# Two-layer graph network: the sums' addition moved behind the one-hots in the vector engine's order, and more filler matmuls at the start

## The chip, the cores and the metric

One core of a Trainium2 chip runs the whole program. The metric is the device time of one execution in microseconds (us); lower is better. The engines are named as in the profile: PE (TensorE matmul) and PEld (its weight load), DVE (VectorE), ACT (ScalarE), POOL (GpSimd), SP (SyncE, here only a DMA queue).

## The reference

The graph has N = 3125 nodes of 64 features and 103,125 directed edges, sorted by target node `dst`. Cut to what matters:

```python
x_t  = leaky(x @ W1n + b1n) @ W2n + b2n            # node MLP, 3125 x 64
e_t  = leaky(edge_attr @ W1e + b1e) @ W2e + b2e    # edge MLP, 103125 x 64
agg  = segment_sum(x_t[src] * e_t * dp_scale, dst)
x1   = layernorm(x + layernorm(x + agg * res_w) * gamma + beta)   # first layer
msum = segment_sum(x1[src], dst); deg = segment_sum(1, dst)
lin  = concat([x1, msum / max(deg, 1)]) @ W.T + b                  # second layer
out  = layernorm(x1 + lin)
```

## The kernel before

**Start.** The node MLP is computed for 25 blocks of 128 nodes in 7 chunks (`node_hidden`, L851: a 128x512 matmul per chunk; `node_rows`, L861), and its rows are written to the table `xt_table` in HBM, each with a row of the identity behind it. PE begins with `WARM` = 4 filler matmuls (L846) whose result nobody reads. Then it waits for the first part of the transposed node rows (`first_loaded`), computes chunks 0 and 1, waits for the second part (`second_loaded`), and goes on with chunks 2 and 3 and the rows of chunks 0 and 1.

**Main loop.** The edges are worked through in 202 groups of 512 (4 tiles of 128). A ring of 4 buffers holds the gathered rows. For a group g:

- POOL issues 4 indirect DMAs (L601) that fetch `xt_table[src]` for the 4 tiles. It may begin with group g when the messages and the counts of group g-4 are done (`msgs_done`, `a_done`).
- PE runs, in this order in step g: `edge_rows(g+1)` (L893 bias, L897 second edge layer; it waits until the sums of group g-1 are added, `s_added`), `hidden(g+2)` (L885), `sums(g)` (L919: the messages by the one-hot of their target; it waits for `msgs_done`), `adjacency(g)` (L912: how often each source block meets each target of the window; it waits for `a_added` of group g-1), and then whatever work on whole nodes is due: a job `near` (L963, second layer products) or `draw` (L979).
- DVE runs, in step g: `messages(g)` (L1198), `one_hots(g+1)` (L1242 four times, L1243), then extras that only some steps have, then `add_windows(g)`: it loads the window's base (L1260), adds the sums from PSUM to `aggT` (L1251, waits for `s_done`), and adds the counts to the matrix `A` (L1257, waits for `a_done`).
- ACT evaluates the edge activations (L712, L713) and copies keys (L696).

The extras on DVE are: `near_add` (L1388 or L1398, takes up a finished PE job of the step before), `find_nodes` (L1204) and `masks` (L1215, 5 instructions per step in 5 steps in a row), `find_low`, `low_hots`, and the stages of the layer norms of a node batch (`residual`, `spread`, `mix`, `x1_scaled`, `part_rest`, `part_last`: L1300 to L1360).

18 of the groups (every tenth from group 14) are not gathered by POOL but **drawn**: DVE makes masks of the source nodes in steps g-9 to g-5, PE multiplies them with a split table in SBUF (L979, 25 matmuls for each of 4 tiles) in steps g-5 to g-2, and DVE sums the parts (L1398). The order of the instructions on each engine is written out by hand; the semaphores named above hold them together. At the end come the last node batch and the last products.

Of the kernel before, what the change touches and what calls it, by code (L numbers as in the profile page):

```python
# [15 lines left out]
P = 128  # L16
# [4 lines left out]
SLOTS = 2  # L21
RING = 4
SPAN = 20
WARM = 4
WINDOW = 448
PAD_DST = 1 << 14
RUN = 128
# [13 lines left out]
def gnn_kernel(nc, n_edges, x_nat, x_t, src_cols, src_rows, dst_rows, dst_cols, ea_t, W1n_two, W2n_b1n, b2n, W1e, b1e, W2e, b2e,  # L41
               res_w, dp_scale, gamma, beta, W1_t, b1, out):
    N, D = out.shape
# [82 lines left out]
    with ExitStack() as ctx:  # L126
# [22 lines left out]
        base_i = shared[D:D + 1, 0:GROUPS].bitcast(I32)  # L149
# [293 lines left out]
        def last_of(g):  # L443
            return isinstance(g, int) and g == GROUPS - 1
# [396 lines left out]
        def _(pe):  # L841

            pe.wait_ge(zeroed, 1)
            ones = msg[:, :, :, :].rearrange("p s k c -> p (s k c)")
            for _ in range(WARM):
                nc.tensor.matmul(ps[:, 7, 0:2 * P], ones[:, 0:P], ones[:, 0:2 * P], start=True, stop=True)  # L846

            def node_hidden(c):
                b0, nb = CHUNKS[c]
                h = b0 // HALF  # L850
                nc.tensor.matmul(ps[:, c, 0:nb * P], w1n_sb[h * D:(h + 1) * D, :],  # L851
                                 xT[h * D:(h + 1) * D, (b0 - h * HALF) * P:(b0 - h * HALF + nb) * P], start=True,
                                 stop=True).then_inc(node_h, 1)
# [11 lines left out]
            pe.wait_ge(first_loaded, 16 * 2)  # L865
            node_hidden(0)
            node_hidden(1)
            pe.wait_ge(second_loaded, 16)
            for c in range(2, CH + 2, 2):
                for d in range(c, min(c + 2, CH)):  # L870
# [209 lines left out]
        def _(dve):  # L1080
# [172 lines left out]
            def add_counts(g, base):  # L1253
                dve.wait_ge(a_done, g + 1)
                wait_from(dve, a_added, g)
                win = A[:, :, bass.ds(base, SPAN)]
                nc.vector.tensor_tensor(win, ps_a.rearrange("p (b s) -> p b s", s=SPAN), win, ALU.add).then_inc(a_added, 1)  # L1257

            def add_windows(g, sl):
                base = dve.value_load(base_i[0:1, bass.ds(g, 1)], min_val=0, max_val=N - 1)  # L1260
                if last_of(g):
                    add_counts(g, base)
                    add_sums(g, sl, base)
                else:
                    add_sums(g, sl, base)
                    add_counts(g, base)

            def g_window_sums(layer, g, sl):
                dve.wait_ge(g_key_ready[layer], g + 1)
                for w in range(NWIN):  # L1270
# [148 lines left out]
            with dve.If(fast0 == 1):  # L1419

                fast = True
                one_hots(0, 0)

                def step(g, j, turn):
                    messages(g, j, turn)
                    if exists(g + 1):
                        one_hots(g + 1, (j + 1) % SLOTS)
                    if isinstance(g, int) and g == 0:
                        dve.wait_ge(a_zero, 3)
                    for z, c in CLEARS:  # L1430
                        if isinstance(g, int) and g == z + 2:
                            dve.wait_ge(a_zero, 3 + c - CLEARED + 1)
                    if isinstance(g, int) and g == RING - 1:
                        weights()
                    if isinstance(g, int):
                        for c in near_at(g - 1):
                            near_add(c)
                        for n in drawn_at(g + 9):
                            find_nodes(n)
                        for m in range(MASKS_EACH):  # L1440
                            for n in drawn_at(g + 9 - m):
                                masks(n, m * MASKS_EACH, (m + 1) * MASKS_EACH)
                        for n in drawn_at(g + 2):
                            find_low(n)
                        for n in drawn_at(g + 1):
                            low_hots(n)
                    for n in stage_of(g, 8):
                        part_rest(n)
                    for n in stage_of(g, 9):
                        part_last(n)  # L1450
                    for n in stage_of(g, 1):
                        residual(n)
                    for n in stage_of(g, 2):
                        spread(n, 0)
                    for n in stage_of(g, 3):
                        mix(n)
                    for n in stage_of(g, 4):
                        spread(n, 1)
                    for n in stage_of(g, 5):
                        x1_scaled(n)  # L1460
                    add_windows(g, j % SLOTS)

                walk(dve, step)
                dve.wait_ge(a_added, GROUPS)
                dve.wait_ge(s_added, GROUPS)
                node_stages(NB - 1)
                f = 0
                for n, (_, _, upto) in enumerate(PIECES):
                    while f < upto:
                        last_add(f)  # L1470
                        f += 1
                    if n >= 2:
                        fin_scale(n - 2)
                fin_scale(len(PIECES) - 2)
                fin_scale(len(PIECES) - 1)
# [97 lines left out]
```

## Time and profile before

| what | us |
|---|---|
| median of 3 runs | 1013.08 |
| lowest, highest of the 3 runs | 1008.29, 1014.81 |
| the profiled execution, its device time | 1004.45 |
| its span in the profile | 1002.6 |
| mean granted TensorE clock in it | 0.956 of 2.4 GHz |

The profiled execution is one more execution of the same program. Its busy shares are PE 89%, POOL 73%, DVE 73%, PEld 71%, ACT 26%. A busy share counts an instruction from its start to its end; the gap between two DMA issues of POOL is not counted.

### The profile page before, as it was taken

Reading aid. Unit: us, or ns where it says so; the run is one execution under the profiler, and the core shown is the slowest. Engines: PE = TensorE matmul, PEld = TensorE weight load, DVE = VectorE, ACT = ScalarE, POOL = GpSimd, SP = SyncE. Lnnn points to the kernel's source line nnn. Section 1 sums busy time; section 2 is a strip of 40 time slices with the busy share of each in tenths; the row PEclk is TensorE's granted clock in tenths of the full one; section 3 lists DMA queues with packets and bytes.
Section 4 is the critical chain, followed back from the end, with each engine's and each line's share of the span. In section 5 each row is a group of like instructions: output and inputs, shape, how many; then the busy total and the mean of one; then the engine's idle time right before and its main releaser. Section 6 shows DMA issues by size and latency. Waiting matters only on the chain.

```text
span 1002.6 us, 26156 instructions
## 1 busy us (share of the span) xinstructions
PE 889.7 (89%) x8897; PEld 716.7 (71%) x8897; DVE 732.5 (73%) x2599; ACT 258.1 (26%) x757; POOL 728.2 (73%) x746
## 2 busy tenths in 40 slices
PE   6789797989997989979898999879999989998896
PEld 4567585768776777858676887767887868776675
DVE  5776867686875778675878687686868886866765
ACT  3221321222231313231222222222212231222214
POOL 3777777776777777777777677777777777777760
PEclk9879999979999999998999999998999999999998
DMA  7332332322232323232232243232323223222221
GB/s 172 78 78 68 75 77 70 85 63 72 62 78 67 84 67 81 68 76 68 75 84 69 73 118 81 68 79 67 74 65 82 70 76 81 59 75 67 69 53 37
DMA packets 118443, 75.43 MB, mean 75 GB/s; under 512 B 78165, under 2 KB 105941, under 8 KB 118309
## 3 DMA queue, kind: packets, MB, share of 16 engines
q0 software_dynamic: 23488, 48.15, 18.3%
q1 hardware_dynamic: 91333, 24.26, 10.6%
q10 hardware_dynamic: 3488, 1.31, 0.5%
q8 instruction: 75, 1.23, 0.5%
q14 instruction: 59, 0.48, 0.2%
HBM read 69.97 MB, written 2.44 MB: 72 GB/s over the span
## 4 chain that ended last, share of the span: by engine, by line
PE 59%; POOL 12%; DVE 12%; issue 10%; DMA 4%; DVEq 1%; ACT 1%; POOLq 0%; SPq 0%
PE ps L979 15%; PE ps L897 14%; POOL xg L601 12%; PE ps L912 11%; PE ps L919 6%; PE ps L885 6%; PE ps L963 4%; DVE oh_key L1242 3%; PE ps L893 3%; DVE A L1215 2%; DMA xg<-xt_table,idx 2%; DVE msg L1198 1%; ACT fin_sq L730 1%; PE ps L861 1%; DMA w1n_sb<-W1n_two 1%
## 5 line engine op out<-in xcount | busy, mean ns | idle before, releaser
L601 POOL DMA_INDIRECT xg<-xt_table,idx x734 | 722.1, 984 | 243.6 <-issue 208.7
L712 ACT ACTIVATE hT<-ps,cols 128x256 f32<-128x256 f32 x202 | 95.6, 473 | 636.0 <-PE ps L885 631.9
L1242 DVE TENSOR_SCALAR oh_key<-iota_k,keyf 128x500 bf16<-128x500 f16 x808 | 245.5, 365 | 1.2 <-ACT keyf L696 1.2
L897 PE MATMUL ps<-w2e_bd,hT 128*128 128x128 f32 x1616 | 243.9, 296 | 0.0
L897 PEld LDWEIGHTS ps<-w2e_bd,hT 128*128 128x128 f32 x1616 | 204.3, 199 | 26.0 <-issue 2.0
L912 PE MATMUL ps<-oh_key,xg 128*128 128x500 bf16 x736 | 190.7, 382 | 1.0 <-DVE A L1257 1.0
L1257 DVE TENSOR_TENSOR A<-ps,A 128x500 f32 x202 | 136.2, 674 | 69.3 <-PE ps L912 67.1
L979 PE MATMUL ps<-A 128*128 128x192 bf16 x1800 | 169.1, 254 | 8.3 <-DVE A L1215 8.2
L979 PEld LDWEIGHTS ps<-A 128*128 128x128 bf16 x1800 | 155.8, 101 | 26.1 <-DVE A L1215 15.0
L919 PEld LDWEIGHTS ps<-oh_rel,msg 128*65 128x65 f32 x1616 | 126.6, 145 | 20.7 <-DVE msg L1198 20.5
L919 PE MATMUL ps<-oh_rel,msg 128*65 128x20 f32 x1616 | 126.3, 214 | 16.9 <-DVE msg L1198 16.8
L885 PE MATMUL ps<-ea,w1e_bd 128*128 128x128 f32 x808 | 129.2, 285 | 9.0 <-DVE shared L1154 9.0
L1198 DVE TENSOR_TENSOR msg<-ps,xg 128x256 f32<-128x256 f32 x184 | 76.7, 417 | 77.5 <-DMA xg<-xt_table,idx 34.3
L885 PEld LDWEIGHTS ps<-ea,w1e_bd 128*128 128x128 f32 x808 | 112.0, 201 | 9.1 <-issue 9.1
L893 PE MATMUL ps<-shared,ones_row 3*128 3x256 bf16 x202 | 56.3, 279 | 64.5 <-DVE blocks L1251 60.3
L1215 DVE TENSOR_SCALAR A<-A 128x512 bf16<-128x512 int16 x450 | 108.1, 303 | 0.6
L893 PEld LDWEIGHTS ps<-shared,ones_row 3*128 3x128 bf16 x202 | 18.4, 91 | 119.0 <-issue 116.5
L1251 DVE TENSOR_TENSOR blocks<-ps,blocks 65x20 f32 x202 | 34.2, 169 | 88.0 <-PE ps L919 69.2
L912 PEld LDWEIGHTS ps<-oh_key,xg 128*128 128x128 bf16 x736 | 65.2, 106 | 45.8 <-issue 5.1
L713 ACT ACTIVATE hT<-ps,cols 128x256 f32<-128x256 f32 x202 | 94.2, 466 | 0.0
L963 PEld LDWEIGHTS ps<-blocks,A 128*128 128x128 bf16 (+1 forms) x1875 | 61.1, 99 | 10.8 <-issue 1.7
L963 PE MATMUL ps<-blocks,A 128*128 128x64 bf16 (+1 forms) x1875 | 62.9, 194 | 0.6 <-issue 0.4
(109 smaller groups left out, 411.8 us busy)
## 6 DMA issues: line engine op xcount, KB each, us to landing
ea<-ea_t SPq DMA_DIRECT2D x202, 64.0 KB
xg<-xt_table,idx POOLq DMA_INDIRECT x734
A<-src_rows SPq DMA_DIRECT2D x18, 256.0 KB
idx<-src_cols SPq DMA_DIRECT2D x202, 2.0 KB
xt_table<-ident_h ACTq DMA_DIRECT2D x1, 800.0 KB, 11.0
xt_table<-xt_sb SPq DMA_DIRECT2D x6, 128.0 KB, 2.0
A<-A SPq DMA_DIRECT2D x2, 384.0 KB
out<-acc SPq DMA_DIRECT2D x5, 128.0 KB
```

Of the source, the lines that this page charges most:

```text
L601: nc.gpsimd.indirect_dma_start(out=rows[:, j, k, :], out_offset=None, in_=table[:, :], in_offset=bass.IndirectOffsetOnAxis(ap=index[:, j, ...
L712: nc.scalar.activation(hT[:, s, 0, :, :], z, ACT.Relu, bias=b1e_up[:, 0:1], scale=1.0 - SLOPE)
L885: mm = nc.tensor.matmul(ps_h[sl][:, a * P:(a + 1) * P], w1e_bd[:, a, :], ea[:, j, :], start=True, stop=True)
L893: nc.tensor.matmul(ps_e[sl], ones_row[:, :], b2e_rows.rearrange("a k d -> a (k d)"), start=True, stop=False)
L897: mm = nc.tensor.matmul(ps_e[sl][:, a * P:(a + 1) * P], hT[:, sl, part, a, :], w2e_bd[:, :], start=False, stop=(a == 1 and part == 1))
L912: mm = nc.tensor.matmul(ps_a, hot, oh_key[:, sl, k, :], start=(k == 0), stop=(k == TILES - 1))
L919: mm = nc.tensor.matmul(ps_s[sl], msg[:, sl, k, :], oh_rel[:, sl, k, :], start=(k == 0), stop=(k == TILES - 1))
L963: mm = nc.tensor.matmul(ps[0:m, bank, (d - d0) * D:(d - d0 + 1) * D], A[:, hb, d * P:d * P + m], blocks[:, hb, k * D // 2:(k + 1) * D // 2 ...
L979: mm = nc.tensor.matmul(ps[:, 5 + c % 2, 0:PARTS * D], mask_of(n, hb)[:, k * P:(k + 1) * P], table_rows(n, hb), start=(hb == 0), stop=(hb ...
L1215: ins = nc.vector.tensor_scalar(mask_of(n, hb).rearrange("p (a e) -> p a e", a=2), node_of(n), float(P * hb), None, ALU.is_equal)
L1242: nc.vector.tensor_scalar(oh_key[:, sl, k, :], iota_k[:, 0:KEYS], kf[:, KEY, k:k + 1], None, ALU.is_equal)
L1257: nc.vector.tensor_tensor(win, ps_a.rearrange("p (b s) -> p b s", s=SPAN), win, ALU.add).then_inc(a_added, 1)
```

## The change

Three constants and two places differ. On PE, `WARM` goes from 4 to 8, and 4 more filler matmuls of the same kind (`KEEP`) are put between chunk 1 and the wait for `second_loaded`. On DVE, `add_windows` is dissolved: the base is loaded and the sums are added directly behind `one_hots(g+1)`, ahead of all extras; the counts are added where they were, behind the extras. Steps without extras keep their order, and the very last group still adds its counts first.

```diff
-WARM = 4
+WARM = 8
+KEEP = 4
...
-            for _ in range(WARM):
-                nc.tensor.matmul(ps[:, 7, 0:2 * P], ones[:, 0:P], ones[:, 0:2 * P], start=True, stop=True)
+            def warm(count):
+                for _ in range(count):
+                    nc.tensor.matmul(ps[:, 7, 0:2 * P], ones[:, 0:P], ones[:, 0:2 * P], start=True, stop=True)
+
+            warm(WARM)
...
             node_hidden(0)
             node_hidden(1)
+            warm(KEEP)
             pe.wait_ge(second_loaded, 16)
...
                     if isinstance(g, int) and g == 0:
                         dve.wait_ge(a_zero, 3)
+                    base = dve.value_load(base_i[0:1, bass.ds(g, 1)], min_val=0, max_val=N - 1)
+                    if not last_of(g):
+                        add_sums(g, j % SLOTS, base)
                     for z, c in CLEARS:
...
                         x1_scaled(n)
-                    add_windows(g, j % SLOTS)
+                    add_counts(g, base)
+                    if last_of(g):
+                        add_sums(g, j % SLOTS, base)
```

DVE, a step with masks and one layer-norm stage (L1309). `oh_key`, `oh_rel` are the one-hots, `blocks` holds the sums, `A<-ps` is the counts' addition. Before:

```order
L1242 TENSOR_SCALAR oh_key<-iota_k,keyf 128x500 [waits s_done,a_done,keyf_ready]
L1242 TENSOR_SCALAR oh_key<-iota_k,keyf 128x500 x3
L1243 TENSOR_TENSOR oh_rel<-cols,keyf 128x80
L1215 TENSOR_SCALAR A<-A 128x512 [waits near_done,node_found]
L1215 TENSOR_SCALAR A<-A 128x512 x4
L1309 TENSOR_REDUCE stat<-tmp 128x4 [waits squared]
L1260 TENSOR_LOAD shared
L1260 ISA x2
L1251 ISA [waits s_added,s_done]
L1251 TENSOR_TENSOR blocks<-ps,blocks 65x20
L1257 ISA [waits a_added,a_done]
L1257 TENSOR_TENSOR A<-ps,A 128x25x20
```

The same step after the change:

```order
L1248 TENSOR_SCALAR oh_key<-iota_k,keyf 128x500 [waits s_done,a_done,keyf_ready]
L1248 TENSOR_SCALAR oh_key<-iota_k,keyf 128x500 x3
L1249 TENSOR_TENSOR oh_rel<-cols,keyf 128x80
L1427 TENSOR_LOAD shared
L1427 ISA x2
L1257 ISA [waits s_added,s_done]
L1257 TENSOR_TENSOR blocks<-ps,blocks 65x20
L1221 TENSOR_SCALAR A<-A 128x512 [waits near_done,node_found]
L1221 TENSOR_SCALAR A<-A 128x512 x4
L1306 TENSOR_REDUCE stat<-tmp 128x4 [waits squared]
L1263 ISA [waits a_added,a_done]
L1263 TENSOR_TENSOR A<-ps,A 128x25x20
```

The wait for `s_done` and the sums' addition have moved past the masks and the stage; these now stand behind that wait. No instruction was added or removed.

PE, the start of the program. Before:

```order
L846 MATMUL ps<-msg 128x256 [waits zeroed]
L846 MATMUL ps<-msg 128x256 x3
L851 MATMUL ps<-xT,w1n_sb 128x512 [waits first_loaded]
L851 MATMUL ps<-xT,w1n_sb 128x512
L851 MATMUL ps<-xT,w1n_sb 128x512 [waits second_loaded]
L851 MATMUL ps<-xT,w1n_sb 128x512
L861 MATMUL ps<-w2n_sb,hidT 128x64 [waits node_act,bias_loaded]
```

After:

```order
L849 MATMUL ps<-msg 128x256 [waits zeroed]
L849 MATMUL ps<-msg 128x256 x7
L856 MATMUL ps<-xT,w1n_sb 128x512 [waits first_loaded]
L856 MATMUL ps<-xT,w1n_sb 128x512
L849 MATMUL ps<-msg 128x256 x4
L856 MATMUL ps<-xT,w1n_sb 128x512 [waits second_loaded]
L856 MATMUL ps<-xT,w1n_sb 128x512
L866 MATMUL ps<-w2n_sb,hidT 128x64 [waits node_act,bias_loaded]
```

Eight fillers stand ahead of the first node chunk instead of four, and four stand between chunks 1 and 2, ahead of the wait for the second part.

## Rows read from the trace of the kernel before

**Rows 1.** The page's head: the span, and the chain that ended last by engine.

```profile
span 1002.6 us, 26156 instructions
...
PE 59%; POOL 12%; DVE 12%; issue 10%; DMA 4%; DVEq 1%; ACT 1%; POOLq 0%; SPq 0%
```

**Rows 2.** Waits by engine: who waited for whom; us in total, times, longest.

```profile
PE ps L893 <- DVE blocks L1251: 60.3, 57, 3.4
PE ps L919 <- DVE msg L1198: 16.8, 18, 2.5
...
DVE blocks L1251 <- PE ps L919: 69.2, 64, 1.9
...
POOL xg L601 <- issue: 208.7, 679, 1.8
POOL xg L601 <- PE ps L912: 15.5, 39, 2.6
...
POOL xg L601 <- DVE msg L1198: 4.5, 14, 0.5
```

**Rows 3.** Costliest groups: xcount, busy us and mean ns, idle before and releaser.

```profile
L601 POOL DMA_INDIRECT xg<-xt_table,idx x734 | 722.1, 984 | 243.6 <-issue 208.7
```

**Rows 4.** Single lines: ns min/median/max, first and last start in us.

```profile
L601 POOL DMA_INDIRECT xg<-xt_table,idx x734: 938/944/2774, 21.5 to 971.6; - x184
L1215 DVE TENSOR_SCALAR A<-A x450: 270/280/486, 57.8 to 874.3; 128x512 bf16<-128x512 int16 x150
```

**Rows 5.** Stretches of 10 us: busy of PE, PEld, DVE, ACT, POOL; clock, DMA, GB/s.

```profile
0.00:10.00 10.00, 7.10 (x16) 3.62 (x16) 1.62 (x8) 2.82 (x5) 6.06 (x12) 1.00 0.82 206
160.00:170.00 10.00, 6.80 (x52) 4.58 (x50) 6.81 (x27) 2.07 (x6) 7.56 (x9) 1.00 0.25 65
230.00:240.00 10.00, 10.00 (x95) 8.34 (x94) 5.17 (x19) 2.31 (x8) 5.67 (x6) 1.00 0.19 48
390.00:400.00 10.00, 8.45 (x87) 6.90 (x88) 10.00 (x36) 2.35 (x8) 7.63 (x8) 1.00 0.26 68
```

**Rows 6.** POOL's timeline: start us, duration us, [idle before, releaser].

```profile
231.36 0.95 POOL L601 DMA_INDIRECT xg<-xt_table,idx  x1 [0.30 <-issue]
234.89 0.94 POOL L601 DMA_INDIRECT xg<-xt_table,idx  x1 [2.58 <-PE ps L912]
...
344.78 1.44 POOL L601 DMA_INDIRECT xg<-xt_table,idx  x1 [0.30 <-issue]
346.52 1.55 POOL L601 DMA_INDIRECT xg<-xt_table,idx  x1 [0.30 <-issue]
```

**Rows 7.** DVE's timeline, a mask step (group 68).

```profile
344.66 0.40 DVE L1198 TENSOR_TENSOR msg<-ps,xg 128x256 f32<-128x256 f32 x1
344.99 1.10 DVE L1242 TENSOR_SCALAR oh_key<-iota_k,keyf 128x500 bf16<-128x500 f16 x4
346.02 0.22 DVE L1243 TENSOR_TENSOR oh_rel<-cols,keyf 128x80 f32<-128x80 f32 x1
346.18 1.08 DVE L1215 TENSOR_SCALAR A<-A 128x512 bf16<-128x512 int16 x5
347.19 0.16 DVE L1251 TENSOR_TENSOR blocks<-ps,blocks 65x20 f32 x1
347.52 0.68 DVE L1257 TENSOR_TENSOR A<-ps,A 128x500 f32 x1 [0.17 <-PE ps L912]
348.11 0.41 DVE L1198 TENSOR_TENSOR msg<-ps,xg 128x256 f32<-128x256 f32 x1
```

**Rows 8.** PE's timeline at the start.

```profile
2.04 3.78 PE L846 MATMUL ps<-msg 128*128 128x256 f32 x8 [2.04 <-DVE cols L1094]
6.68 3.78 PE L851 MATMUL ps<-xT,w1n_sb 64*128 64x512 f32 x8 [0.86 <-DMA w1n_sb<-W1n_two]
10.47 2.10 PE L861 MATMUL ps<-w2n_sb,hidT 128*128 128x64 f32 x16
12.50 1.13 PE L851 MATMUL ps<-xT,w1n_sb 64*128 64x512 f32 x4
```

More of the change, by code:

```diff
@@ L1257, in add_counts @@
                 nc.vector.tensor_tensor(win, ps_a.rearrange("p (b s) -> p b s", s=SPAN), win, ALU.add).then_inc(a_added, 1)
[L1259 to L1266, printed above, removed]
             def g_window_sums(layer, g, sl):
```

## The prediction

> **What bounds the kernel now.** I read the chain that ended last first, and it misleads. PE has 59% of it and POOL 12% [rows 1], and among the waits PE loses 60.3 us in 57 places to the sums' addition of DVE [rows 2]. That is just the wait which the change attacks, and 60.3 of 1002.6 us would be 6%. So the second view is POOL's own line. POOL issues 734 gathers, the first at 21.5 us, the last at 971.6 us [rows 4]; with that one's 0.94 us it works over 951.0 us. Its busy time is 722.1 us [rows 3]. Between two gathers lies a gap of 208.7/679 = 0.307 us that no other engine causes [rows 2]; 733 of them are 225.0 us. Busy time and these gaps make 947.1 us, so about 3.9 us of POOL's whole working time is waiting for anybody. The other count agrees: 15.5 us behind PE's counts in 39 gaps and 4.5 us behind DVE's messages in 14 gaps [rows 2], less 53 x 0.307 = 16.3 us that those gaps have anyway, leaves 3.7 us. The longest single one is 2.58 us at 234.89 [rows 6].
>
> So POOL sets the pace: a gathered group takes 4 x (0.944 + 0.307) = 5.0 us. PE's waits are mostly the room it has beside that. The stretches show three kinds of phase [rows 5]. From 160 to 170 us PE is busy 6.80 of 10 us, at the full clock, and POOL 7.56, which with the gaps is all it can do. From 230 to 240 us, in the draws, PE is busy all 10 us and POOL only 5.67; this is where the 2.58 us was lost. From 390 to 400 us, in a mask phase, DVE is busy 10.00 of 10 us and PE 8.45.
>
> The second cost inside POOL is the gathers' own length: the median is 944 ns, the mean 984 ns [rows 3, 4]. Over 734 gathers that is 29 us more than at the median. The two long ones at 344.78 (1.44 us) and 346.52 (1.55 us) [rows 6] lie beside DVE's one-hots from 344.99 and its masks from 346.18 to 347.26 [rows 7].
>
> **The change, part by part: DVE's order.** In a mask step DVE runs from message to message in 348.11 - 344.66 = 3.45 us with next to no pause [rows 7]: message, one-hots, masks, the sums' addition, then the counts'. The change adds no instruction and takes none away, so where DVE is full the step still lasts 3.45 us. PE may begin the next edge rows earlier by the masks' 1.01 us (346.18 to 347.19), but its next `sums` needs the next message, which DVE gives no earlier. The wait at L893 shrinks and the one at L919, now 16.8 us [rows 2], grows by nearly as much. I book 0 for the wait itself. In the draw phases PE is full, and an earlier release gives it nothing either. What can be won is that PE enters a draw phase less late, and so holds up POOL less: at most 3.9 us. I take 2, since the waits of POOL fall where PE is busy without a pause and only the lateness it brings along can go. The bounds are 3.9 us won and 4 us lost. The loss is this: DVE waits for `sums` 69.2 us in 64 places [rows 2], and an extra that stood ahead of this wait and ran while PE was still at work now stands behind it. It is hidden by `adjacency` only as far as that lasts, and the counts, and the next message with them, come later. I bound it by one more loss of POOL like the longest, 2.58 us, and half of another.
>
> The base is loaded earlier and its register is held over the extras; that load ran ahead of DVE's arithmetic before and I book 0. What covers it is the one-hots' 1.10 us [rows 7]; without this cover a load could cost a part of one-hots' time in each step with extras, still under the 5.0 us that POOL needs.
>
> **The start.** Before, four fillers take 2.04 to 5.82 us, the node chunks 0 to 3 run from 6.68 to 10.46 in 3.78 us, and the rows of chunk 0 start at 10.47 [rows 8]. The clock column says 1.00 for these first 10 us [rows 5], but the durations do not: two chunks take 1.13 us at 12.50 and four took 3.78 us at 6.68 [rows 8], 1.89 us for two. So the first ten microseconds ran at the lower level, 1.2 GHz, and the later ones at 2.4. Eight fillers at the lower level reach from 2.04 to about 9.2 us (3.4 to 3.8 us for each four), 2.5 us past the start of chunk 0. Before, the clock rose near 10.5 us, behind a stretch with a pause of 0.86 us in it; if the fillers, without a pause from 2.04 on, lift it three microseconds earlier, at 7.5, they end near 8.2. Chunks 0 and 1 then take 1.1 us instead of 1.9, four fillers more 1.8 us (half of 3.4 to 3.8), chunks 2 and 3 another 1.1: the rows of chunk 0 start near 12.0 instead of 10.47. The second part of the node rows was no real wait, since the chunks ran on without a pause in PE's line [rows 8]; the four fillers there cover little and cost their time. From 10.47 on PE ran at 2.4 GHz already, so nothing is won behind. The first gather and the group flags hang on these rows, and I book +1.5 us. Bounds: if the clock rises no earlier than before, +3 us; if in other executions the unchanged kernel is still slow in its first rows, whose 2.10 us [rows 8] would be 4.2, the change saves up to 2 us there.
>
> The Trainium skill, "TensorE: Matmul & The Clock Gate", part 1 on the clock gate, says that the number of slow matmuls at a start differs from one execution to the next of the same kernel. By that the start's term is a different one in each execution, within the same bounds.
>
> **The sum.** On the profiled execution: 1004.45 + 1.5 - 2 = 1004.0 us. This execution is 3.8 us under the lowest of the three timed ones and 8.6 under their median. The mean of all four is 1010.2, and the sum's 0.5 less gives 1009.7. I round it down to **1009 us**, because the slower executions may hold more of the waits that can go.
>
> **The rivals.** *The gathers change their length.* The order of DVE's work against POOL's is shifted in the 90 mask steps (450 masks, 5 in each [rows 4]). Both signs are open.
>
> Slower: the gather at 346.52 started 0.34 us into the masks and took 1.55 us, 0.61 more than the median; after the change the masks start later by the addition's 0.16 us [rows 7] and by what DVE waits for PE's sums. If in the steady phase a gather now starts early in the masks, each block of masks may cost 0.61 us; from 17 more hits of 90 on it is 10 us. With 35 more it is 21 us and the time is 1030 us. For it speaks that DVE and POOL keep a fixed distance wherever POOL sets the pace, so that a bad distance repeats; against it, that 0.16 us is little.
>
> Faster: the addition now stands between one-hots and masks. If what holds the gathers is the unbroken run of the two, some of the 29 us go; half of them gives 994 us. For it speaks the pair of long gathers over just this run; against it, that gathers which start within the masks stay blocked.
>
> The Trainium skill, "SBUF - State Buffer", section "Who interferes with whom", says that a tensor_scalar in a two-port mode takes the port pair that VectorE and GpSimd share for the whole instruction and that the other engine is blocked until it ends, with descriptor writing among what is blocked. By that rule masks and one-hots could both block, and a PSUM addition would not, so the rule speaks for both rivals; the two rows above are what this trace shows of it.
>
> *PE was the bound after all.* Then the 60.3 us fall away and time goes to 950 us. POOL's count of 3.9 us excludes that, unless PE's lateness makes the gathers long.
>
> *The extras lose their cover.* POOL is held up at some draws by 2.58 us more; four such places give +10 us, 1018 us. The clock belongs here: from 160 to 170 us it was 1.00 with PE busy 6.80 us, and every fall of it before a draw makes PE late.
>
> **How the numbers follow.** POOL still sets the pace: 0.62, 1001 to 1014 us. Shorter gathers: 0.18, 988 to 1002. Longer gathers: 0.11, 1014 to 1035. Lost cover: 0.07, 1012 to 1022. PE the bound: 0.02. The forecast lies 4.1 us below the median of before, and the medians of a few executions scatter by about 5 us, so about 1% is what such a measurement can tell from no change. Faster by over 1% (under 1002.9): the shorter gathers and a piece of the first case, 0.21. Slower by over 1% (above 1023.2): 0.09 from longer gathers, 0.02 from the rest, 0.11. Within 1%: 0.68. The range leaves out half of the shorter gathers and most of the longer ones: 995 to 1020 us.
>
> **What the profile after would show.** Right: POOL's wait behind L912 and the messages together under 20 us, its working time again about 945 to 955 us; PE's wait for the sums' addition well under 60.3 us and its wait for the messages well above 16.8 us; the mask step near 3.45 us; the rows of chunk 0 starting at 11 to 13 us. Wrong: a mean gather under 965 or over 1005 ns, which is 15 us either way; PE's two waits falling together while POOL's working time shrinks.

## The result: 1.7% slower

The median of the changed kernel is 1028.89 us (1027.01 to 1032.38, 4 runs) against 1010.68 us (1006.51 to 1014.81, 4 runs) for the kernel before: ratio 1.0169, 95% interval 1.0127 to 1.021. An execution more than 1.5% above the fastest of its kernel is left out of every ratio here. The forecast was 1009 us in a range of 995 to 1020. The profiled execution took 1030.76 us, 26.3 more than that of before; the medians differ by 18.2 us. Everything read from a profile below, counts included, is of one execution of each kernel, and that of before, 1004.45 us, lies below all four timed ones above.

In the profile of the changed kernel line numbers are shifted: gathers L602, bias of the edge rows L899 (before L893), second edge layer L903, counts on PE L918 (L912), sums on PE L925 (L919), messages L1204, masks L1221, one-hots L1248, the sums' addition L1257 (L1251), the counts' addition L1263. The page's head of it, the span and the chain by engine:

```profile
span 1029.0 us, 26188 instructions
...
PE 58%; POOL 14%; issue 13%; DVE 9%; DMA 3%; DVEq 1%; ACT 1%; POOLq 0%; SPq 0%
```

Its waits (who waited for whom, us in total, times, longest):

```profile
POOL xg L602 <- issue: 210.4, 686, 1.3
DVE blocks L1257 <- PE ps L925: 111.5, 85, 3.4
...
DVE msg L1204 <- issue: 77.5, 42, 4.4
PE ps L925 <- DVE msg L1204: 77.2, 51, 4.4
...
POOL xg L602 <- PE ps L918: 10.4, 34, 0.3
...
POOL xg L602 <- DVE msg L1204: 3.4, 11, 0.3
```

The wait that the change attacks is gone from the list: PE's 60.3 us behind the sums' addition [rows 2]. PE's wait for the messages, 16.8 us [rows 2], is now 77.2 us. Together the two were 77.1 us and are 77.2: the wait has moved. That the sums agree so closely, in executions 26 us apart, is partly chance. DVE in its turn waits for PE's sums 111.5 us instead of 69.2. POOL's real waits have gone: 10.4 + 3.4 us in 45 gaps is what 45 gaps of 0.307 us take anyway.

The time went into POOL's own line (the group of the page, and the single line with ns min/median/max and first and last start):

```profile
L602 POOL DMA_INDIRECT xg<-xt_table,idx x734 | 747.8, 1019 | 240.6 <-issue 210.4
```

```profile
L602 POOL DMA_INDIRECT xg<-xt_table,idx x734: 940/944/2902, 22.7 to 994.4; - x184
```

The median gather takes 944 ns as before, the mean 1019 instead of 984 [rows 3, 4]: 734 gathers are 25.7 us more. POOL works over 994.4 + 0.94 - 22.7 = 972.6 us (951.0 before), and that is its busy 747.8 plus 733 gaps of 0.307 us (225.0) to the last microsecond. The span's 26.4 us are the 21.6 of POOL's work, 1.2 us by which the first gather starts later (22.7 instead of 21.5), and 3.6 us at the end. There a run of 255 of PE's products took 10.54 us in this execution, the granted clock being 0.67 from 1010 to 1020 us, and 8.06 before, with the clock at 1.00 from 985 to 995 us. That is 2.5 of the 3.6 us. From PE's timeline, the change and then before:

```profile
1010.81 10.54 PE L969 MATMUL ps<-blocks,A 128*72 128x64 bf16 x255
```

```profile
986.84 8.06 PE L963 MATMUL ps<-blocks,A 128*72 128x64 bf16 x255
```

### The profile page after: what moved, and what is told of

Its sections match the earlier page's. It is cut to its first block, busy times and chain, and to the rows that moved or that the text cites. A ratio compares the mean times of both kernels' runs of the same rounds, so it can differ in the third digit from the quotient of the medians.

```text
span 1029.0 us, 26188 instructions
## 1 busy us (share of the span) xinstructions
PE 911.9 (89%) x8913; PEld 725.7 (71%) x8913; DVE 722.3 (70%) x2599; ACT 262.5 (26%) x757; POOL 753.9 (73%) x746
## 3 DMA queue, kind: packets, MB, share of 16 engines
q1 hardware_dynamic: 91333, 24.26, 10.4%
## 4 chain that ended last, share of the span: by engine, by line
PE 58%; POOL 14%; issue 13%; DVE 9%; DMA 3%; DVEq 1%; ACT 1%; POOLq 0%; SPq 0%
PE ps L985 14%; POOL xg L602 14%; PE ps L903 13%; PE ps L918 10%; PE ps L925 7%; PE ps L891 5%; PE ps L969 5%; DMA xg<-xt_table,idx 3%; PE ps L899 2%; DVE A L1221 2%; DVE msg L1204 2%; DVE oh_key L1248 1%; DVE A L1263 1%; PE ps L849 1%; DVEq L1427 1%
## 5 line engine op out<-in xcount | busy, mean ns | idle before, releaser
L602 POOL DMA_INDIRECT xg<-xt_table,idx x734 | 747.8, 1019 | 240.6 <-issue 210.4
L903 PE MATMUL ps<-w2e_bd,hT 128*128 128x128 f32 x1616 | 248.2, 300 | 0.0
L1248 DVE TENSOR_SCALAR oh_key<-iota_k,keyf 128x500 bf16<-128x500 f16 x808 | 244.8, 364 | 1.2 <-ACT keyf L697 1.2
L903 PEld LDWEIGHTS ps<-w2e_bd,hT 128*128 128x128 f32 x1616 | 208.2, 201 | 26.0 <-issue 3.1
L925 PE MATMUL ps<-oh_rel,msg 128*65 128x20 f32 x1616 | 129.9, 216 | 78.0 <-DVE msg L1204 77.2
L918 PE MATMUL ps<-oh_key,xg 128*128 128x500 bf16 x736 | 194.1, 387 | 1.0 <-DVE A L1263 1.0
L925 PEld LDWEIGHTS ps<-oh_rel,msg 128*65 128x65 f32 x1616 | 124.1, 145 | 91.7 <-DVE msg L1204 91.1
L985 PE MATMUL ps<-A 128*128 128x192 bf16 x1800 | 164.3, 249 | 10.6 <-DVE A L1221 10.5
L985 PEld LDWEIGHTS ps<-A 128*128 128x128 bf16 x1800 | 151.7, 99 | 28.5 <-DVE A L1221 18.2
L1204 DVE TENSOR_TENSOR msg<-ps,xg 128x256 f32<-128x256 f32 x184 | 76.8, 417 | 130.7 <-issue 77.5
L1263 DVE TENSOR_TENSOR A<-ps,A 128x500 f32 x202 | 135.8, 672 | 24.0 <-PE ps L918 20.4
L1257 DVE TENSOR_TENSOR blocks<-ps,blocks 65x20 f32 x202 | 34.4, 170 | 118.2 <-PE ps L925 111.5
L1221 DVE TENSOR_SCALAR A<-A 128x512 bf16<-128x512 int16 x450 | 102.5, 290 | 1.0 <-issue 0.3
L918 PEld LDWEIGHTS ps<-oh_key,xg 128*128 128x128 bf16 x736 | 65.9, 107 | 47.0 <-issue 7.3
L969 PEld LDWEIGHTS ps<-blocks,A 128*128 128x128 bf16 (+1 forms) x1875 | 64.2, 102 | 15.0 <-issue 9.3
L969 PE MATMUL ps<-blocks,A 128*128 128x64 bf16 (+1 forms) x1875 | 66.7, 197 | 2.0 <-issue 0.9
L899 PE MATMUL ps<-shared,ones_row 3*128 3x256 bf16 x202 | 57.5, 284 | 3.9 <-issue 3.1
L899 PEld LDWEIGHTS ps<-shared,ones_row 3*128 3x128 bf16 x202 | 18.4, 91 | 58.3 <-issue 55.0
```

Source lines behind the costliest of these rows:

```text
L602: nc.gpsimd.indirect_dma_start(out=rows[:, j, k, :], out_offset=None, in_=table[:, :], in_offset=bass.IndirectOffsetOnAxis(ap=index[:, j, ...
L899: nc.tensor.matmul(ps_e[sl], ones_row[:, :], b2e_rows.rearrange("a k d -> a (k d)"), start=True, stop=False)
L903: mm = nc.tensor.matmul(ps_e[sl][:, a * P:(a + 1) * P], hT[:, sl, part, a, :], w2e_bd[:, :], start=False, stop=(a == 1 and part == 1))
L918: mm = nc.tensor.matmul(ps_a, hot, oh_key[:, sl, k, :], start=(k == 0), stop=(k == TILES - 1))
L925: mm = nc.tensor.matmul(ps_s[sl], msg[:, sl, k, :], oh_rel[:, sl, k, :], start=(k == 0), stop=(k == TILES - 1))
L969: mm = nc.tensor.matmul(ps[0:m, bank, (d - d0) * D:(d - d0 + 1) * D], A[:, hb, d * P:d * P + m], blocks[:, hb, k * D // 2:(k + 1) * D // 2 ...
```

## Where the gathers get long

A block here is the five masks of one mask step (90 blocks); a hit is a block with a gather of more than 1.2 us that starts at most 1 us ahead of its first mask or within it. Counted in the trace, 15 of 90 blocks are hits before and 49 after. Beside the masks the gathers' time above 944 ns is 18.0 us before and 45.9 after; away from them it is 11.2 and 9.1. So all of the 25.7 us stands beside the masks. A hit in the changed kernel, DVE's timeline and then POOL's:

```profile
66.55 0.42 DVE L1204 TENSOR_TENSOR msg<-ps,xg 128x256 f32<-128x256 f32 x1
66.89 1.22 DVE L1248 TENSOR_SCALAR oh_key<-iota_k,keyf 128x500 bf16<-128x500 f16 x4
68.03 0.23 DVE L1249 TENSOR_TENSOR oh_rel<-cols,keyf 128x80 f32<-128x80 f32 x1
68.18 0.17 DVE L1257 TENSOR_TENSOR blocks<-ps,blocks 65x20 f32 x1
68.27 1.09 DVE L1221 TENSOR_SCALAR A<-A 128x512 bf16<-128x512 int16 x5
69.28 0.67 DVE L1263 TENSOR_TENSOR A<-ps,A 128x500 f32 x1
```

```profile
66.54 0.94 POOL L602 DMA_INDIRECT xg<-xt_table,idx  x1 [0.31 <-issue]
67.79 1.69 POOL L602 DMA_INDIRECT xg<-xt_table,idx  x1 [0.30 <-issue]
69.78 0.94 POOL L602 DMA_INDIRECT xg<-xt_table,idx  x1 [0.30 <-issue]
```

A gather at the same place before, 0.32 us ahead of the one-hots' end (71.99), kept its length, and the masks took longer:

```profile
72.07 1.26 DVE L1215 TENSOR_SCALAR A<-A 128x512 bf16<-128x512 int16 x5
```

```profile
71.67 0.94 POOL L601 DMA_INDIRECT xg<-xt_table,idx  x1 [0.30 <-issue]
```

In the changed kernel the gather at 67.79 starts 0.48 us ahead of the masks and ends at 69.48, 0.12 us behind the last mask's end (69.36). The long one at 344.78 in the kernel before ended in the same way, at 346.22 [rows 6], 0.13 us behind the one-hots' end at 346.09 [rows 7]. DVE's run of tensor_scalar holds the gather, and it ends when the run ends. The run is not held in turn: its five masks take 1.09 us. The median block took 1.21 us before. There are two main outcomes when the two engines meet. In one the gather takes 0.94 us and the block is stretched by 0.1 to 0.2 us, which costs POOL nothing; in the other the block takes 1.09 us and the gather mostly 0.55 to 1.95 us more, which costs POOL all of it. I call the first "POOL comes first" and the second "DVE comes first"; the traces show the durations and not who asked first. Blocks under 1.11 us: 19 of 90 before, 57 after.

Where the long gathers start tells two kinds of hit apart, by the first long gather of each block. Within the masks, 0.0 to 0.5 us behind their start: 12 hits before, 18 after. At 0.35 to 0.7 us ahead of them, as at 67.79: 0 before, 21 after. The rest is 3 and 10. So most of the 34 more hits are of the second kind.

The Trainium skill, "SBUF - State Buffer", section "Who interferes with whom", says of the port pair shared by VectorE and GpSimd that, where VectorE runs in a two-port mode, whoever issues first holds the pair for the whole instruction and the other is blocked fully. The trace agrees with the two outcomes, but the time for which POOL is held is not one instruction's: the 0.75 us at 67.79 are more than three of the five masks, which follow one another by some 0.20 us.

## The experiments

Each was timed against the kernel before on the same chip. The letters in the expectations: A, the masks meet the gathers worse; B, the extras behind the sums' addition lose their cover. C and K are defined where they come, and C is another theory in experiments 13 and 14 than in 1 and 2.

**1. DVE's order alone** (`WARM` 4 and no `KEEP`, with the new order).

```diff
-WARM = 8
-KEEP = 4
+WARM = 4
+KEEP = 0
```

> The change's order of DVE with the fillers of before (4, none behind chunk 1). Theory A (the masks now meet the gathers at a bad distance, so gathers get longer): nearly all of the loss stays, 1025 to 1029 us, gathers' mean near 1015 ns against 984 before. Theory B (extras behind the wait for the sums lose their cover, POOL is held up): also slow, but gathers' mean stays near 985 ns and POOL's waits behind the counts and messages grow. Theory C (the fillers delay the start and disturb the clock): 1010 us, as before.

1022.45 us (1018.96 to 1028.48), ratio 1.0122 (1.0032 to 1.0213). Mean gather 1009 ns, POOL's work 964.6 us (13.6 more than before), 49 hits. Theory A had put the time a little higher, at 1025 us or more. The loss is the order's. This profile also began late: its first gather starts at 28.5 us (see the last section), so its length can't be held against that of before as it stands.

**2. The fillers alone** (the order of before, `WARM` 8 and `KEEP` 4).

> DVE's order of before with the change's 8 and 4 fillers. Theories A and B: 1011 to 1013 us, the first gather 1.2 us later than in the profile of before (21.5 us) and nothing else. Theory C: 1020 us or more.

1008.26 us (1001.41 to 1019.22, 10 runs), ratio 0.9945 (0.9898 to 0.9991), mean gather 987 ns, 15 hits. Less than the 1011 us or more that all three theories had: the fillers cost nothing that can be measured. Of the 26.4 us in the profile they own the later first gather at most.

**3. Only the masks back ahead of the sums' addition.** Experiment 1 with `find_nodes` and `masks` moved ahead of `add_sums`; all other extras stay behind it.

```diff
 base = dve.value_load(...)
+if isinstance(g, int):
+    for n in drawn_at(g + 9):
+        find_nodes(n)
+    for m in range(MASKS_EACH):
+        for n in drawn_at(g + 9 - m):
+            masks(n, m * MASKS_EACH, (m + 1) * MASKS_EACH)
 if not last_of(g):
     add_sums(g, j % SLOTS, base)
 ...                # and gone from its place among the extras
```

> As dve_only, but find_nodes and the masks stand ahead of the sums' addition, directly behind the one-hots as before; all other extras stay behind it. Theory A: the masks are back at their old distance from the message, 1008 to 1014 us, gathers' mean 980 to 990 ns. Theory B: the layer-norm stages and the additions of finished products still stand behind the wait, so most of the loss stays, over 1020 us.

1000.96 us (998.14 to 1008.32, 10 runs), ratio 0.9937 (0.9898 to 0.9977): 0.6% under the kernel before, and below the 1008 to 1014 us that theory A had. Its gathers and two of its waits:

```profile
L602 POOL DMA_INDIRECT xg<-xt_table,idx x734 | 720.8, 982 | 241.0 <-issue 213.3
```

```profile
PE ps L899 <- DVE blocks L1257: 39.0, 43, 1.7
PE ps L925 <- DVE msg L1204: 29.7, 31, 2.5
...
POOL xg L602 <- PE ps L918: 10.7, 35, 0.3
```

The mean gather is back at 982 ns, 14 hits. The other extras stand behind the wait for `s_done` as in the changed kernel, and POOL loses nothing to them (0.3 us at the longest). B falls, and the loss is tied to the masks' place against the sums' addition. The window's base is loaded ahead of the masks here as in the changed kernel, so that load is not what costs. POOL's real waiting is gone here as well, and its work takes 947.6 us, 3.4 less than before: 1.3 us of that are shorter gathers (720.8 instead of 722.1), the other 2.1 less idle time between gathers, about the gain that the forecast had booked for the order.

**4. A pad in front of the masks in the new order** (experiment 1 with two reductions of 64 elements that wait for nothing, behind the sums' addition).

```diff
 for n in drawn_at(g + 9 - m):
+    filler(64)   # nc.vector.tensor_reduce(spare[:, i:i+1], gam_bc[:, 0:64], ...)
+    filler(64)
     masks(n, m * MASKS_EACH, (m + 1) * MASKS_EACH)
```

> As dve_only, with two reductions of 64 elements (nobody reads their results, about 0.15 us each) ahead of each block of five masks: the masks start 0.3 us later still. Theory A in its strong form (a gather that starts 0.48 us ahead of the masks is held, one that starts 0.7 us ahead is not): faster than dve_only in spite of 90 x 0.3 us more work on DVE, 1005 to 1018 us, gathers' mean under 1000 ns. Theory B or a general crowding of DVE: slower than dve_only, 1030 us or more.

1036.09 us, ratio 1.0263 (1.0182 to 1.0345), mean gather 1026 ns, 50 hits. The strong form of A is refuted: later masks meet the gathers no better. The time is where the expectation had put B or crowding on DVE, but the gathers, and not POOL's waits, are what grew: its work of 978.6 us is 752.9 us busy and 733 gaps.

**5, 6. Most masks left out, in either order.** One of the five masks of a step is computed for 16 of the 18 drawn groups; the other four are left out.

```diff
-for hb in range(h0, h1):
+for hb in range(h0, h1 if n in (0, MOVED.index(True)) else h0 + 1):
```

> dve_only's order (1022.5 us against 1009.3 of before), but for 16 of the 18 drawn groups only one mask of each block of five is written, the others are left from an earlier group (work left out). Theory A (long gathers come from the unbroken block of masks): gathers' mean falls from 1009 ns to under 960 ns, and the time to 985 to 998 us, equal to few_old_order within 1%. Theory B (extras behind the wait for the sums): the order still costs, few_new_order stays 8 us or more above few_old_order.

> The order of before with the same masks left out. Theory A: gathers' mean falls from 984 ns to about 955 ns, 985 to 998 us. Theory B: the same, since this order has its cover; few_new_order then lies well above it.

New order 990.13 us (0.9762 of before), old order 985.66 us (0.9713); the gathers in the new order, and in the old:

```profile
L602 POOL DMA_INDIRECT xg<-xt_table,idx x734 | 706.6, 963 | 245.9 <-issue 212.2
```

```profile
L601 POOL DMA_INDIRECT xg<-xt_table,idx x734 | 700.1, 954 | 248.1 <-issue 211.0
```

The excess over 944 ns, 48 us in experiment 1 and 29 before, falls to 14 and 7 us. The orders differ by 4.5 us instead of some 12, and the intervals of their ratios (0.9675 to 0.985 and 0.9627 to 0.9798) overlap, so this difference is not resolved. PE's wait for the messages is still 57.7 us in the new order, and POOL's work is 931.3 us there and 927.0 in the old one, a difference that the gathers' 6.5 us cover: the moved wait costs POOL nothing here; long gathers do.

**7. Short pauses between the masks** (experiment 1 with a 2-element reduction between every two of the five).

> dve_only with all masks, and between each two masks a reduction of 2 elements that nobody reads (4 per block, about 0.06 us each). Theory A, if what counts is that the block is unbroken (POOL gets in at the first pause): gathers' mean near 965 ns and 1000 to 1010 us. If what counts is any mask at all being under way, or if POOL can't use so short a pause: gathers as long as in dve_only or longer, 1022 to 1030 us. Theory B: 1025 us or more.

The ten runs lie in two groups: five from 1005.28 to 1018.00 us, for which the ratio is 0.9987 (0.9934 to 1.0041), and five from 1021.31 to 1024.02. The profile is of the longest, 1024.02, with a late start (first gather at 28.2 us); what the gathers did in the shorter ones isn't known. Even so hits fall in it from 49 to 29, against a mean gather of 999 ns where A had hoped for 965. A gather that starts at the first mask is 0.47 us longer instead of 0.92. The nine gathers that start 0.48 us ahead of the masks, with the addition and 0.16 us between, all keep 0.94 us, while gathers that start 0.2 us into the masks are up to 0.95 us longer, as in experiment 1. So at the place of 67.79 the unbroken run is what holds POOL, and pauses of 0.06 us free it; within the run they do so only in part.

**8. Both together**, experiment 3 with the fillers:

> masks_ahead (1001.0 us) with the change's 8 and 4 fillers: a candidate for the best version. The fillers alone gave 1008.3 against 1009.3 us. If the two add up, 1000 us; if the fillers only shift the start, 1001 to 1003 us.

1006.89 us, on a chip on which before took 1010.08; ratio 0.9943 (0.9902 to 0.9983), against 0.9937 without them: no difference, and not the 1000 us of two gains added up.

**9, 10. Masks one by one behind the one-hots**, in the order of experiment 3 and in that of before.

```diff
-def one_hots(g, sl):
+def one_hots(g, sl, between=iter(())):
     ...
+    next(between, None)   # one mask behind each one-hot
```

> masks_ahead (sums added behind the masks, 1001 us), but the five masks stand one by one behind the four one-hots and the fifth behind oh_rel; find_nodes goes ahead of them. Theory A with one-hots that don't hold POOL (in steps without masks the gathers beside them are at most 0.15 us long over the median): no more than one mask in a row, gathers' mean under 965 ns, 985 to 995 us. If the one-hots hold POOL as the masks do, the unbroken run is now 2 us: gathers' mean over 1000 ns and over 1015 us. Theory B: as masks_ahead, 1001 us.

> The kernel before with the same interleaving; the sums' addition stays behind all extras. Theory A: gathers' mean under 965 ns, 990 to 1000 us, a little slower than interleaved_new_order. Theory B: 1009 us.

Ratios 0.9933 (0.9893 to 0.9973) and 0.9934 (0.9891 to 0.9977). Medians of 1009.49 and 1004.05 us (before took 1013.66 on that chip), 26 and 17 hits, mean gathers of 997 and 973 ns where A had under 965: A's hope for short gathers failed in both. One-hots and masks are now one run of some 2.1 us, and the longest gather takes 3.08 us (2.77 before, 3.14 in experiment 3). No gain over experiment 3.

**11 to 14. How long must the pause be?** In the order of before, reductions that wait for nothing go between one-hots and masks. In order of length, not of time: one of 20 elements, one of 64, two and four of 64. The edit with one of 64:

```diff
 for n in drawn_at(g + 9 - m):
+    filler(64)
     masks(n, m * MASKS_EACH, (m + 1) * MASKS_EACH)
```

> The order of before, with one added reduction of 20 elements (about 0.07 us, waiting for nothing) between the one-hots and each block of masks: a pause of about 0.15 us there instead of 0.08, as long as the 0.16 us that the sums' addition makes in the changed order where it doesn't wait (35 of 41 such blocks had a long gather there; with a pause of about 0.21 us by a reduction of 64 elements 11 of 49 had one). A, the length of the pause alone decides: 35 or more of the 90 blocks with a gather above 1.2 us, mean gather 1000 to 1015 ns, time 1 to 2% above before. K, what fills the pause decides too (the sums' addition reads PSUM, the reduction SBUF) or its wait for PE: 15 to 22 blocks, mean gather 984 to 992 ns, time within 0.5% of before.

> The kernel before, with one reduction of 64 elements (about 0.15 us, no wait, nobody reads it) between the one-hots and each block of five masks; the sums' addition stays behind the extras. It puts the masks where the change puts them, without its order of waits. Theory A (the distance between gathers and masks is the cause): slow like the change, 1018 to 1028 us, gathers' mean 1005 to 1020 ns. Theory B (the order of the waits): 1010 us, gathers' mean 984 ns.

> The order of before, with two added reductions of 64 elements (about 0.26 us together, waiting for nothing) between the one-hots and each of the 90 blocks of masks, so that the pause between the last one-hot and the first mask grows from 0.08 to about 0.34 us, more than the 0.22 to 0.27 us of the two slow orders. A, the pause alone decides: as in the slow orders some 45 to 50 of the 90 blocks have a gather above 1.2 us beside them, masks at their full speed (blocks of 1.09 us instead of 1.21), mean gather 1005 to 1020 ns, time 1.2 to 2% above before. C, it needs the addition's wait for PE (with the pause uneven, and tied to PE): the masks' blocks stay stretched or at least no more than 25 of them have a long gather, mean gather 984 to 992 ns, time within 0.5% of before.

> As the run with two reductions, with four (about 0.5 us, pause about 0.6 us, total 0.5 us more DVE work in each of 90 mask steps, which POOL's 5.0 us a group covers except where DVE is full, as in the mask phases: up to 5 us of time by that alone). A, the pause alone decides: a gather that starts at the same place against the one-hots now starts 0.9 us ahead of the masks and is done with its port before them; either the long gathers fall again to 15 to 25 blocks (the narrow form of A, in which a distance of 0.3 to 0.5 us is bad), or they stay at 45 to 50 (the wide form, in which any pause that lets DVE's masks begin on their own is bad). C, the wait for PE decides: 15 to 25 blocks, mean gather 984 to 992 ns.

| kernel | median pause, one-hots' end to masks | hits of 90 | blocks under 1.11 us | mean gather, ns | ratio |
|---|---|---|---|---|---|
| before | 0.08 | 15 | 19 | 984 | 1 |
| masks ahead (3) | 0.07 | 14 | 15 | 982 | 0.9937 |
| one of 20 | 0.16 | 22 | 26 | 993 | 0.9996 |
| one of 64 | 0.21 | 19 | 32 | 988 | 1.0016 |
| two of 64 | 0.33 | 49 | 50 | 1010 | 1.0185 |
| four of 64 | 0.59 | 77 | 80 | 1051 | 1.0445 |
| DVE's order alone (1) | 0.22 | 49 | 62 | 1009 | 1.0122 |
| the change | 0.27 | 49 | 57 | 1019 | 1.0169 |
| new order, pad (4) | 0.44 | 50 | 60 | 1026 | 1.0263 |

The intervals: one of 20, 0.9958 to 1.0034; one of 64, 0.9976 to 1.0057; two, 1.0141 to 1.0228; four, 1.0387 to 1.0502. Against the expectations: one of 64 was to be as slow as the change by theory A, and was not; two came out as A, the pause alone, had it; with four, 77 hits are more than either form of A had.

With two reductions a loss as large as that of the change is there, in the old order and without any wait for PE in the pause: a later mask block alone suffices for such a loss. It also shows how small the lever is, 0.26 us of DVE time in each of 90 steps. POOL doesn't wait for DVE's longer steps: 17.1 us in 55 gaps behind PE's counts and DVE's messages is what 55 gaps take anyway (16.9). One of its hits, DVE and POOL:

```profile
67.44 0.23 DVE L1249 TENSOR_TENSOR oh_rel<-cols,keyf 128x80 f32<-128x80 f32 x1
67.60 0.33 DVE L1203 TENSOR_REDUCE spare<-gam_bc 128x1 f32<-128x64 f32 x2
67.85 1.08 DVE L1221 TENSOR_SCALAR A<-A 128x512 bf16<-128x512 int16 x5
```

```profile
68.19 1.56 POOL L603 DMA_INDIRECT xg<-xt_table,idx  x1 [0.30 <-PE ps L914]
```

The gather starts 0.34 us into the masks and is 0.62 us longer. All 37 gathers of that run which start 0.0 to 0.5 us into a block are long (by 0.55 to 0.95 us); the 36 which start 0.5 to 0.9 us into it are 0.08 us longer each. Before, 28 gathers started at +0.0 to +0.5, of which 12 were long, and 57 at +0.5 to +1.1, where it costs 0.08. So the block that comes 0.25 us later brings 9 more gathers into the bad stretch, and, what counts for more, a gather that starts there is now always long, where before 16 of 28 were not.

This is not the changed kernel over again. 37 of the 49 hits with two reductions have their long gather within the masks; in the changed kernel 18 have, and 21 have it at the place of 67.79, where with two reductions only 3 have. The loss is alike and its make-up isn't.

**What the short pauses leave open.** With 0.16 and 0.21 us by a reduction no time is lost that can be measured, while in the changed kernel 35 of the 41 blocks with a pause of 0.12 to 0.18 us are hits, and in experiment 1 32 of 40. It isn't the distance. In the run with the short reduction gathers start 0.48 us ahead of the masks with a pause of 0.16 us, as at 67.79 above; DVE and POOL of one such place:

```profile
73.09 1.17 DVE L1248 TENSOR_SCALAR oh_key<-iota_k,keyf 128x500 bf16<-128x500 f16 x4
74.19 0.23 DVE L1249 TENSOR_TENSOR oh_rel<-cols,keyf 128x80 f32<-128x80 f32 x1
74.34 0.16 DVE L1203 TENSOR_REDUCE spare<-gam_bc 128x1 f32<-128x20 f32 x1
74.42 1.18 DVE L1221 TENSOR_SCALAR A<-A 128x512 bf16<-128x512 int16 x5
```

```profile
73.94 0.94 POOL L603 DMA_INDIRECT xg<-xt_table,idx  x1 [0.30 <-issue]
```

The gather keeps its 0.94 us and the masks are stretched to 1.18. Of the gathers at this place (0.32 to 0.36 us ahead of the one-hots' end, pause 0.15 to 0.16 us) 3 of 25 are hits here, 16 of 16 in the changed kernel and 21 of 21 in experiment 1. The run as a whole came out as K had it, at the edge of its ranges (22 hits, 993 ns). So K holds for this part: at one distance and with one pause, what stands in the pause decides. There it is an addition that reads PSUM, with an instruction ahead of it that looks at semaphores even when it needn't wait; here a reduction that reads SBUF and waits for nothing. The two differences weren't parted: a wait-free instruction that reads PSUM, and a reduction behind a wait that is already met, weren't tried. Why the addition lets DVE in first stays open, and with it the cause of the larger part of the added hits.

## Why the prediction was wrong, by its steps

- **POOL sets the pace: right.** Its working time is busy time plus gaps to the microsecond in the changed kernel and to within 8 us in every kernel run, and the move of 60 us from one PE wait to another cost POOL no waiting. PE's first wait went to nothing (well under 60.3 expected), the second to 77.2 us (well above 16.8).
- **The order's term, -2 us with bounds -3.9 and +4: right for what it counted.** The real waits went, and experiment 3 has the gain: 2.1 us less in gaps, and POOL's work 3.4 us shorter in all. B, the +4 end, did not come. As the term of the whole order it lacks the gathers, which the sum held at nothing.
- **The step that failed** is the term that the sum left out: longer gathers, held at nothing and put at 0.11 among the rivals, with the words against it "that 0.16 us is little". The gathers came out 25.7 us longer in all (mean 1019 ns instead of 984), where the sum had 0. The rival was the right one, and its numbers came close: 35 more hits, 21 us and 1030 us were reckoned; 34 more hits (0.82 us each instead of 0.61), 25.7 us and 1028.89 us came.
- **Why that rival's fit is in good part luck.** The mechanism reckoned was a gather that starts early in the masks, and of that kind there are only 6 more (18 hits instead of 12); 21 hits start some 0.48 us ahead of the masks, a place with no hit before and none in the rival. Nor is the addition's place a matter of distance alone: 35 of the 49 hits stand in the 41 blocks whose pause is 0.12 to 0.18 us, the addition's own time with no wait for PE in it, and a reduction of the same 0.16 us lost nothing (0.9996, 0.9958 to 1.0034). So "0.16 us is little" was true of a shift by 0.16 us, and false of an addition in that place, for a reason that stays open. What the trace of before could have told is that long and harmless gathers lie close together: 57 gathers start at +0.5 to +1.1 us of the masks and cost 0.08 us each, and some ten at +0.3 are 0.61 us long. An argument from a small number needed a row that says how far apart they are. The fixed distance that repeats, named for the rival, does show: 16 of 16 gathers at the one place.
- **The rival's size of the shift.** The masks come later not by 0.16 us only but in other blocks by DVE's wait for PE's sums too, 42 us more of it in all; the pause's median is 0.27 us. 14 of the 49 hits stand in blocks with a pause over 0.18 us.
- **The rival on shorter gathers, 0.18: wrong.** The addition between one-hots and masks does break the run, and it doesn't free POOL: with it the hits rose from 15 to 49.
- **The start, +1.5 us: right in size.** First gather 22.7 instead of 21.5 (+1.2), the rows of chunk 0 at 11.84 (12.0 forecast, 11 to 13 the bound). PE's timeline of the changed kernel:

```profile
2.04 5.82 PE L849 MATMUL ps<-msg 128*128 128x256 f32 x16 [2.04 <-DVE cols L1100]
7.79 1.13 PE L856 MATMUL ps<-xT,w1n_sb 64*128 64x512 f32 x4
8.85 1.99 PE L849 MATMUL ps<-msg 128*128 128x256 f32 x8
10.78 1.13 PE L856 MATMUL ps<-xT,w1n_sb 64*128 64x512 f32 x4
11.84 2.00 PE L866 MATMUL ps<-w2n_sb,hidT 128*128 128x64 f32 x16
```

  The eight fillers end at 7.86 and all chunks run at 1.13 us for two, so the clock rose within them. If the first four took until 5.82 as before, the other four took 2.0 us instead of 3.8: the clock rose near 6 us, earlier than the 7.5 assumed, and the fillers' end, put at 8.2, came sooner. The bound below, 2 us saved, was too narrow: see the last section.
- **The range.** It left out most of the longer gathers' case, 1014 to 1035, since that case had 0.11, and the time lies in it. With a chance as large as the forecast's own uncertainty about the distance deserved, it would have reached to 1035.
- **Its own signs.** A mean gather over 1005 ns was named as a sign of being wrong, and 1019 came; POOL's working time was to be 945 to 955 us, and was 972.6. Its waits under 20 us in all (13.8) and PE's two waits came as said. (In the rival on lost cover, four places of 2.58 us on 1009 give 1019 us and not 1018.)
- **The mask step: as said.** From the message to the end of the counts' addition the step above takes 69.95 - 66.55 = 3.40 us, the one of [rows 7] 348.20 - 344.66 = 3.54.

## What to carry to other kernels

Where POOL sets the pace, the place of DVE's runs of tensor_scalar against POOL's gathers is a cost of its own: look at the runs' length and the gathers' length together, and count how many gathers start where. An edit that shifts such a run by tenths of a microsecond in a repeated step, or puts another instruction ahead of it, should get a forecast with two ends as long as nothing shows that the place is safe: here a pause of 0.16 or 0.21 us by a reduction cost nothing that could be measured, one of 0.33 us by two reductions 1.85%, and the addition in that place 1.2%. Keep the run directly behind the instruction it stood behind, and move only the rest: in experiment 3 that gave 0.6% without the loss.

## What the runs showed of the hardware beyond that

The start has two forms. Of the 13 profiles without the added fillers 7 have the first gather at 21.0 to 21.5 us and 6 at 28.1 to 28.6. PE's timeline of one of the latter (old order, few masks), and the stretch from 10 to 20 us of it (busy of PE, PEld, DVE, ACT, POOL; clock, DMA share, GB/s):

```profile
6.00 1.13 PE L851 MATMUL ps<-xT,w1n_sb 64*128 64x512 f32 x4 [0.23 <-DMA w1n_sb<-W1n_two]
8.98 2.08 PE L851 MATMUL ps<-xT,w1n_sb 64*128 64x512 f32 x4 [1.85 <-DMA xT<-x_t]
10.99 3.67 PE L861 MATMUL ps<-w2n_sb,hidT 128*128 128x64 f32 x16
...
20.93 4.10 PE L861 MATMUL ps<-w2n_sb,hidT 128*128 128x64 f32 x18
```

```profile
10.00:20.00 10.00, 10.00 (x40) 7.39 (x36) 4.09 (x7) 2.53 (x4) 0.00 (x0) 0.50 0.54 155
```

Chunks 0 and 1 run at 2.4 GHz at 6.00 (1.13 us for the two), then PE waits 1.85 us for the node rows' second part, and from 8.98 on it runs at 1.2 GHz (2.08 us for two chunks; the granted clock is 0.50 from 10 to 20 us) through the stretch shown: 3.67 us for 16 products instead of 2.00. In the late profiles the first gather comes 7 us later. In the three profiles with the added fillers (the change, experiments 2 and 8) it starts at 22.3, 22.7 and 23.6 us, never at 28. So the fillers cost about 1 us in the one form and save some 5 in the other; three profiles don't prove it, and the ratio of experiment 8 to 3 shows no gain. The wait for the second part, which the prediction called no real wait from the one profile of before, is 0.61 to 1.85 us in each of the other twelve profiles without the fillers. PE came out of it at the high clock in six of them and at the low one in six, and those six are the late starts.

The Trainium skill, "TensorE: Matmul & The Clock Gate", part 1, says that the number of slow matmuls at a start differs between executions of the same kernel; the two forms here, 21 and 28 us for the first gather, agree, in profiles of kernels that start alike.
